# The second layer's sorted expert rounds: second weights and biases of all experts on chip, picked by a TensorE register, and the first transfers issued in the router's stage

**Trace summary.** The page is one execution under the profiler, slowest core; times in us unless marked ns, Lnnn a source line. Parts: engine busy times, 40 slices in busy tenths (PEclk is TensorE's granted clock), DMA queues, the critical chain, the costliest instruction groups (busy, mean ns, idle before and its releaser), DMA issues. The chain is left out here.

```text
span 1006.1 us, 12036 instructions
## 1 busy us (share of the span) xinstructions
PE 579.5 (58%) x3286; PEld 464.1 (46%) x3287; DVE 590.3 (59%) x1846; ACT 385.6 (38%) x1050; POOL 422.4 (42%) x472
## 2 busy tenths in 40 slices
PE   1960447489954208572164036759973432999965
PEld 0420344377743107461031033647753322899965
DVE  2489356599954406354859971529997447344423
ACT  3565467444425005352621036431113411455522
POOL 2005345287733235363512020259972112676621
PEclk9985557799985558796578557969996555899987
DMA  5700000000000049792000000000000100999924
GB/s 212 183 1 0 1 0 1 0 1 2 1 2 1 16 119 282 239 313 86 0 0 0 0 1 0 1 0 1 1 1 0 43 0 26 345 332 322 317 98 123
DMA packets 48290, 77.23 MB, mean 77 GB/s; under 512 B 5416, under 2 KB 29488, under 8 KB 48096
## 3 DMA queue, kind: packets, MB, share of 16 engines
q1 hardware_dynamic: 43088, 61.44, 19.5%
q0 software_dynamic: 4848, 10.75, 3.3%
q10 hardware_dynamic: 288, 4.28, 1.1%
HBM read 61.58 MB, written 14.87 MB: 76 GB/s over the span
## 5 line engine op out<-in xcount | busy, mean ns | idle before, releaser
L221 POOL TENSOR_TENSOR RSTD<-VPE,MHALF 128x4 f32<-128x4 f32 x72 | 82.0, 1139 | 282.4 <-DVE VPE L175 282.4
L257 PE MATMUL PS<-W,XNW 128*128 128x128 f32 x128 | 34.0, 419 | 188.2 <-ACT XNW L242 102.9
L257 PEld LDWEIGHTS PS<-W,XNW 128*128 128x128 f32 x128 | 22.4, 212 | 197.3 <-ACT XNW L242 186.0
L2020 DVE SCALAR_TENSOR_TENSOR x_GG<-PS,x_W,x_GE 128x128 f32<-128x128 f32 x156 | 43.9, 344 | 67.5 <-ACT x_GE L1986 67.5
L1942 PE MATMUL PS<-x_XT,x_W 128*128 128x128 f32 x624 | 78.8, 282 | 0.0
L1942 PEld LDWEIGHTS PS<-x_XT,x_W 128*128 128x128 f32 x624 | 75.6, 198 | 0.0
L242 ACT ACTIVATE XNW<-X,NMR,RSTD 128x128 f32<-128x128 f32 x128 | 52.7, 482 | 37.9 <-POOL NMR L223 37.9
L1986 ACT ACTIVATE x_GE<-PS,x_W 128x128 f32<-128x128 f32 x156 | 44.5, 368 | 50.5 <-PE PS L1942 50.5
L1700 POOL TENSOR_TENSOR h_PR<-h_QK 128x1024 f32<-128x1024 f32 x32 | 61.0, 1928 | 6.6 <-ACT h_QK L1671 6.6
L1640 PE MATMUL PS<-h_PR,W 128*128 128x256 f32 x256 | 61.4, 394 | 1.3 <-POOL h_PR L1700 1.3
L1640 PEld LDWEIGHTS PS<-h_PR,W 128*128 128x128 f32 x256 | 47.8, 194 | 14.8 <-POOL h_PR L1700 5.2
(11 more groups left out here) (392 smaller groups left out, 1726.8 us busy)
## 6 DMA issues: line engine op xcount, KB each, us to landing
x_W<-in_l3w SPq DMA_DIRECT2D x39, 512.0 KB, 4.5
m_WE<-in_l1w SPq DMA_DIRECT2D x46, 321.0 KB, 4.2
x_W<-in_l3w SPq DMA_DIRECT2D x39, 260.0 KB, 6.2
W<-in_pack ACTq DMA_DIRECT2D x1, 3603.5 KB
b_rows<-ZERO SPq DMA_DIRECT2D x1, 2967.0 KB, 18.1
m_XB<-b_rows SPq DMA_DIRECT2D x23, 129.0 KB, 4.0
x_YR<-y_rows SPq DMA_DIRECT2D x8, 256.0 KB, 5.0
s_rows<-ZERO SPq DMA_DIRECT2D x1, 1518.0 KB, 8.3
```

What stands on the lines that cost most here:

```text
L221: c.nc.gpsimd.tensor_tensor(c.RSTD[:, sl, :], c.VPE[:, sl, :], c.MHALF[:, 0:GT], ALU.pow).then_inc(c.rstd_ready, 1)
L257: last = c.nc.tensor.transpose(bank[:, P * j:P * j + P], c.XN[:, GT * g + j, :], c.w("ident"))
L2020: nc.vector.scalar_tensor_tensor(GG[i % 2][:, k, :], x1_bank[i % 2][:, NSL * k:NSL * k + NSL], W2[i % NB][:, KC * D + k:KC * D + k + 1], G ...
```

**Starting point.**

| | us |
|---|---|
| time, median of 3 runs | 1012.74 (1009.22 to 1016.6) |
| the profiled execution's own time | 1007.96 |
| its span in the trace | 1006.1 |
| first round, first and last row transfer issued at | 371.99 to 405.79 |
| second round's first row transfers issued at | 420.05 |
| last weight transfer issued at | 451.2 |

**Reference program.**

```python
def _L1_ffn_ref(x, gate_W, gate_b, W1, b1, W2, b2, ln_gamma, ln_beta):
    D, E, H, TOP_K, ALPHA = 128, 8, 256, 2, 0.5
    def _experts_all(x, W1, b1, W2, b2):
        h = jax.nn.relu(jnp.einsum('bld,edh->eblh', x, W1) + b1[:, None, None, :])
        return jnp.einsum('eblh,ehd->ebld', h, W2) + b2[:, None, None, :]
    ...
    gate_weights = softmax(jnp.einsum('bld,de->ble', x, gate_W) + gate_b)
    topk_vals, topk_idx = jax.lax.top_k(gate_weights, TOP_K)
    boost = x
    for i in range(TOP_K):
        eo = _selected_expert(boost, topk_idx[:, :, i], W1, b1, W2, b2)
        outs.append(eo)
        if i < TOP_K - 1:
            boost = boost + ALPHA * eo
    fused = sum(topk_vals[:, :, i:i + 1] * outs[i] for i in range(TOP_K))
    return _layer_norm(x + fused, ln_gamma, ln_beta)
```

**Patch.** The block loaded per tile shrinks to the first weights and first bias (258 columns of 128 rows). The second weights of all eight experts (`W2`, 1 MB) and the second biases (`B2`, one row per expert) are loaded once, in the router's stage. TensorE reads the tile's expert into a register of its own and picks the block with it: 32 of the 46 registers are loaded at the end of the router's stage, 14 at the start of the second round. The second bias becomes a matmul with one row, into the same accumulation; VectorE's addition and its tile `EO` go. SyncE issues the first five weight transfers in the router's stage. GpSimd's scatter may run eight transfers ahead instead of four.

```diff
-L1W = HID1 + 2 * 128 + 2 + 128
+L1W = HID1 + 2
...
+        W2, B2 = sb("W2", [P, E8, 2, D]), sb("B2", [1, E8, D])
+        SC = 8
+        EARLY = 32
+        experts = []
+
+        def expert_number(e, j):
+            return e.value_load(s.expert[0:1, j // n, j % n:j % n + 1], min_val=0, max_val=E8 - 1)
...
+                @block.sync
+                def _(sp):
+                    sp.dma_start(W2[:, :, :, :], w2_dram).then_inc(w2_loaded, 16)
+                    sp.dma_start(B2[:, :, :], b2_dram).then_inc(w2_loaded, 16)
+                    sp.wait_ge(s.experts_ready, 1)
+                    for j in range(AHEAD):
+                        weights(sp, j)
...
                     slots_tensor(c, pe, s)
+                    pe.wait_ge(s.experts_ready, 1)
+                    experts.extend(expert_number(pe, j) for j in range(EARLY))
...
-                        if t >= 4:
-                            pool.wait_ge(scattered[t % 4], 16 * (t // 4))
+                        if t >= SC:
+                            pool.wait_ge(scattered[t % SC], 16 * (t // SC))
...
-                sp.wait_ge(s.experts_ready, 1)
-                for j in range(AHEAD):
-                    weights(j)
...
                         if j + AHEAD < total:
-                            weights(j + AHEAD)
+                            if j + AHEAD >= NB:
+                                sp.wait_ge(h_ready, 2 * (j + AHEAD - NB + 1))
+                            weights(sp, j + AHEAD)
...
                 def down(j):
+                    e = experts[j]
                     if j >= 2:
-                        pe.wait_ge(e_ready, j - 1)
+                        pe.wait_ge(y_ready, j - 1)
+                    nc.tensor.matmul(y_bank[j % 2][:, 0:D], w("ones", rows=1), B2[0:1, bass.ds(e, 1), :].rearrange("p o d -> p (o d)"),
+                                     start=True, stop=False)
                     for k in range(2):
                         pe.wait_ge(h_ready, 2 * j + k + 1)
                         last = nc.tensor.matmul(y_bank[j % 2][:, 0:D], HT[j % 2][:, k, :],
-                                                WE[j % NB][:, W2_AT + D * k:W2_AT + D * k + D], start=(k == 0), stop=(k == 1))
+                                                W2[:, bass.ds(e, 1), k, :].rearrange("p o d -> p (o d)"),
+                                                start=False, stop=(k == 1))
                     last.then_inc(y_made, 1)
 
+                pe.wait_ge(w2_loaded, 32)
                 for r in range(2):
+                    if r == 1:
+                        experts.extend(expert_number(pe, j) for j in range(EARLY, total))
...
-                    v.wait_ge(y_made, j + 1)
-                    tt(eo[:, :], y_bank[j % 2][:, 0:D], WE[j % NB][:, B2_AT:B2_AT + D], ALU.add).then_inc(e_ready, 1)
                     v.wait_ge(j_ready, j + 1)
                     stt(AT2[j % NY][:, :], goal, -1.0, IJ[j % 2][:, :], ALU.add, ALU.add)
-                    v.wait_ge(e_ready, j + 1)
+                    v.wait_ge(y_made, j + 1)
```

More of the change, by code:

```diff
@@ L60, with program @@
 FIRST_W = PACK["wr"][0]
-def program(nc, x_in, pack, b2s, l1w, l3w1, l3w2, out):
+def program(nc, x_in, pack, b2s, l1w, l1w2, l1b2, l3w1, l3w2, out):
     ctx = ExitStack()
@@ L113, in program @@
             l1_attn(c, front)
-        l1_ffn(c, l1w)
+        l1_ffn(c, l1w, l1w2, l1b2)
         l2_attn(c)
@@ L1165, in clear_rows, with l1_ffn @@
                      c.ZERO[:, 0:width].unsqueeze(1).to_broadcast([P, n, width])).then_inc(c.rows_cleared, 16)
-def l1_ffn(c, w_dram):
+def l1_ffn(c, w_dram, w2_dram, b2_dram):
     nc, w, PS = c.nc, c.w, c.PS
@@ L1184, in l1_ffn, with weights @@
         AT1 = sb("AT1", [P, N], U32)
-        row_ready, at_ready, scattered = sem("row_ready"), sem("at_ready"), [sem(f"scattered{i}") for i in range(4)]
+        WE = [sb(f"WE{i}", [P, L1W]) for i in range(NB)]
+        W2, B2 = sb("W2", [P, E8, 2, D]), sb("B2", [1, E8, D])
+        w_loaded, w2_loaded = [sem(f"w_loaded{i}") for i in range(NB)], sem("w2_loaded")
+        SC = 8
+        row_ready, at_ready, scattered = sem("row_ready"), sem("at_ready"), [sem(f"scattered{i}") for i in range(SC)]
+        EARLY = 32
+        experts = []
+        def expert_number(e, j):
+            return e.value_load(s.expert[0:1, j // n, j % n:j % n + 1], min_val=0, max_val=E8 - 1)
+        def weights(sp, j):
+            e = expert_number(sp, j)
+            sp.dma_start(WE[j % NB][:, :], w_dram[bass.ds(e, 1), :, :].rearrange("o p f -> p (o f)"))\
+                .then_inc(w_loaded[j % NB], 16)
         with ExitStack() as ctx1:
@@ L1210, in _ @@
                     for t in range(N):
-                        if t >= 4:
-                            pool.wait_ge(scattered[t % 4], 16 * (t // 4))
+                        if t >= SC:
+                            pool.wait_ge(scattered[t % SC], 16 * (t // SC))
                         nc.gpsimd.indirect_dma_start(c.s_rows[:, :], bass.IndirectOffsetOnAxis(AT1[:, t:t + 1], 0),
-                                                     c.XNW[:, t, :], None).then_inc(scattered[t % 4], 16)
+                                                     c.XNW[:, t, :], None).then_inc(scattered[t % SC], 16)
                 @block.vector
@@ L1232, in _ @@
                     slots_experts(c, v, s)
-        WE = [sb(f"WE{i}", [P, L1W]) for i in range(NB)]
         XB = [sb(f"XB{i}", [P, BW]) for i in range(NX)]
@@ L1237, in l1_ffn @@
         HT = [sb(f"HT{i}", [P, 2, NSL]) for i in range(2)]
-        EO = [sb(f"EO{i}", [P, D]) for i in range(2)]
         YS = [sb(f"YS{i}", [P, BW]) for i in range(NY)]
@@ L1241, in l1_ffn @@
         Y = sb("Y", [P, N, D])
-        w_loaded = [sem(f"w_loaded{i}") for i in range(NB)]
         x_loaded = [sem(f"x_loaded{i}") for i in range(NX)]
         y_put = [sem(f"y_put{i}") for i in range(NY)]
-        x_turned, x_copied, h_made, h_ready, y_made, j_ready, e_ready, y_ready = (sem(n_) for n_ in (
-            "x_turned", "x_copied", "h_made", "h_ready", "y_made", "j_ready", "e_ready", "y_ready"))
+        x_turned, x_copied, h_made, h_ready, y_made, j_ready, y_ready = (sem(n_) for n_ in (
+            "x_turned", "x_copied", "h_made", "h_ready", "y_made", "j_ready", "y_ready"))
         turn_bank, h_bank, y_bank = (PS[0], PS[1]), (PS[2], PS[3]), (PS[4], PS[5])
@@ L1250, in l1_ffn @@
         last_put = lambda k, upto: uses(max(j for j in range(upto) if j % NY == k), NY)
-        W2_AT, B1_AT, B2_AT = HID1, HID1 + 2 * D, HID1 + 2 * D + 2
+        B1_AT = HID1
         with nc.Block() as block:
@@ L1254, in _ @@
             def _(sp):
[L1255 to L1260, removed]
                 def rows(j):
@@ L1267, in rows @@
                     sp.dma_start(XB[j % NX][:, 0:width], src[NSL * i:NSL * i + NSL, :]).then_inc(x_loaded[j % NX], 16)
-                sp.wait_ge(s.experts_ready, 1)
-                for j in range(AHEAD):
-                    weights(j)
                 for r in range(2):
                     if r == 0:
-                        for k in range(4):
-                            sp.wait_ge(scattered[k], 16 * (N // 4))
+                        for k in range(SC):
+                            sp.wait_ge(scattered[k], 16 * (N // SC))
                     else:
@@ L1358, in _ @@
                     r, i = divmod(j, n)
-                    x, y, eo = XB[j % NX], YS[j % NY], EO[j % 2]
+                    x, y, eo = XB[j % NX], YS[j % NY], y_bank[j % 2][:, 0:D]
                     goal = x[:, NEXT:NEXT + 1] if r == 0 else x[:, 2 * D + 1:2 * D + 2]
@@ L1366, in _ @@
                         nc.vector.tensor_copy(y[:, 2 * D:2 * D + 2], x[:, GATE2:GATE2 + 2])
-                    v.wait_ge(y_made, j + 1)
-                    tt(eo[:, :], y_bank[j % 2][:, 0:D], WE[j % NB][:, B2_AT:B2_AT + D], ALU.add).then_inc(e_ready, 1)
                     v.wait_ge(j_ready, j + 1)
                     stt(AT2[j % NY][:, :], goal, -1.0, IJ[j % 2][:, :], ALU.add, ALU.add)
-                    v.wait_ge(e_ready, j + 1)
+                    v.wait_ge(y_made, j + 1)
                     if r == 0:
-                        stt(y[:, 0:D], eo[:, :], 0.5, x[:, 0:D], ALU.mult, ALU.add)
-                        stt(y[:, D:2 * D], eo[:, :], x[:, GATE1:GATE1 + 1], x[:, 0:D], ALU.mult, ALU.add).then_inc(y_ready, 1)
+                        stt(y[:, 0:D], eo, 0.5, x[:, 0:D], ALU.mult, ALU.add)
+                        stt(y[:, D:2 * D], eo, x[:, GATE1:GATE1 + 1], x[:, 0:D], ALU.mult, ALU.add).then_inc(y_ready, 1)
                     else:
-                        stt(y[:, 0:D], eo[:, :], x[:, 2 * D:2 * D + 1], x[:, D:2 * D], ALU.mult, ALU.add).then_inc(y_ready, 1)
+                        stt(y[:, 0:D], eo, x[:, 2 * D:2 * D + 1], x[:, D:2 * D], ALU.mult, ALU.add).then_inc(y_ready, 1)
         base, nv0 = c.n_front, c.n_var
@@ L2092 @@
     out = nc.dram_tensor("out", (NT_TILES, P, D), F32, kind="ExternalOutput").ap()
```

(8 more changed lines are left out.)

**Estimate beforehand.** The prediction took SyncE's issue of two transfers per tile, every 1.57 us, to keep bounding the rounds. Savings of 5.0 + 1 + 2.5, about 8.5 us, with register loads nearly hidden, gave 1004.5 us, range 995 to 1016.

**Effect.** New time over old: 1.0516, so slower.

The changed kernel takes 1065.1 us (1060.31 to 1067.65, 4 runs), the kernel before 1011.71 us on the same chip: a ratio of 1.0516, with a 95% interval of 1.0458 to 1.0573. It is 5% slower; 1004.5 us was forecast, with a range of 995 to 1016 us.

The account below looks back on a forecast made before the run.

Parts of the forecast that it names:

- the bias product adds perhaps 0.2 us, which fits under the beat: Second layer's sorted rounds, TensorE: about 1.05 us busy per tile plus perhaps 0.2 us stays below SyncE's 1.57 us.
- The way to the slower side: Rounds: register arithmetic for three run-time addresses lifts TensorE's tile to 2.0 us, about 1023 us; slower by over 1%: 0.18.
- The sum for all the rest: Router's stage and rounds: 5.0 + 1 + 2.5, about 8.5 us saved.
- 5.0 from the first weight transfers: Router's stage: first five weight transfers move to where SyncE is idle while GpSimd scatters, 5.0 us off the path.
- 1 from the tiles: Rounds: tiles ran at 1.6 us, expected near 1.57 us, so 46 of them give back about 1 us.
- 2.5 from the drains: End of each round: faster landings shorten the drain, 1 to 1.5 us at each of two, entered as 2.5.
- SyncE's beat of 1.57 us: Rounds: SyncE issues one weight and one row transfer per tile every 1.57 us; smaller transfers leave this work unchanged.
- nearly hidden: Router's stage: TensorE's first 32 register loads, about 0.6 us each, take 20 us, ending about when GpSimd's scatter does.

**Why the prediction was wrong.**

The main cause, stated outright: the second bias was added by a matmul with one row, between matmuls with 128 rows. Around it TensorE's weight loads pause for 0.22 us twice per tile, and TensorE's granted clock stays at 0.50, the 1.2 GHz level, through both rounds, so that a tile takes 2.94 us. With that one product widened to 128 rows, all else of the change kept, the kernel took 1000.7 us instead of 1065.1; put alone into the kernel before, the one-row product made it 1073.0 us instead of 1008.9.

- **The step that failed: "the bias product adds perhaps 0.2 us, which fits under the beat".** The beat is the 1.57 us at which SyncE issues a tile's two transfers. The 0.2 us took the full clock for granted and left the product's one row out. At the full clock a product of 128 rows does cost that: 1.22 us per tile against 1.00. With one row the tile went to 2.94 us, 1.37 us over the beat. 46 tiles times 1.37 us is 63 us; less the 8.2 us that the change saves with the product over 128 rows, 55 us are left, and the medians differ by 53.4 us.
- **Most of that is the clock.** At 0.50 a tile takes 2.94 us with the one-row product and 2.35 us with the product over 128 rows, 0.59 us less. From 2.35 us the higher clock takes the 128-row tile to 1.22 us. Had the clock risen with the one row, the tile would have taken about 1.22 + 0.59 = 1.81 us at most (an estimate from these figures, with the 0.59 us not shortened by the clock), 0.24 us over the beat, or 11 us in all. Before the change the clock rose within the first tiles of a round. These are 2 us stretches of the kernel before; TensorE ran without a pause at 0.50, and then was granted the full clock:

```profile
377.00:379.00 2.00, 2.00 (x11) 2.00 (x11) 0.00 (x0) 1.39 (x5) 0.00 (x0) 0.50 0.81 210
379.00:381.00 2.00, 2.00 (x18) 2.00 (x17) 1.61 (x9) 1.09 (x5) 0.59 (x1) 0.87 0.80 233
381.00:383.00 2.00, 2.00 (x20) 2.00 (x20) 2.00 (x13) 1.58 (x6) 1.39 (x3) 1.00 0.86 182
```

  I read the granted clock as given, although a low one nearly doubles every term of TensorE's: 1.92 us per tile against 1.00 before the change.
- **The way to the slower side was named, but by the wrong mechanism.** I feared register arithmetic at the run-time addresses, at 152 ns or more per instruction, and 1023 us. It takes 46 ns on TensorE's sequencer and is hidden: with fixed addresses and the one-row product kept the kernel still took 1062.6 us, and with the bias on VectorE it took 1003.6 us with fixed and 1004.4 us with run-time addresses.
- **The sum for all the rest held, but two of its terms did not.** I had forecast 8.5 us less: 5.0 from the first weight transfers, 1 from the tiles, 2.5 from the drains, while SyncE's beat of 1.57 us stays the bound however much smaller the transfers get. With the bias product of 128 rows the median fell by 8.2 us (1008.9 to 1000.7; the ratio's interval allows 5 to 11), with the bias on VectorE, where a weight transfer stays at 193 KB, by 4.7 us. In the trace with 128 rows the first row transfer is issued at 367.19 (371.99 before), 4.8 us earlier. The beat is 1.57 us again, but the tiles gave nothing: the first round's row transfers take 33.1 us (33.8 before) and the second's 33.0 us (31.6). The drains gave twice what I had put down: the gap between the rounds is 10.7 us (14.3), and the last scatter is issued 7.4 us behind the last row transfer (8.7). That the parts add up to 9 us is in part luck. The gaps shrank together with the landings of rows and weights, 2.4 to 2.5 us (medians) instead of 3.9 to 4.2; that the one made the other is not shown.
- **TensorE's register loads were hidden in the first round, not in the second.** I had called them nearly hidden. The 32 early ones run from 344.5 to 365.6 us in the changed kernel, while GpSimd's last scatter is issued at 363.3 and the first rows are asked for at 366.8. The 14 at the start of the second round are not hidden: with 128 rows the rows had landed at 413.20, the register loads ran until 415.4, and the first transpose ran at 415.60, 2.4 us behind the rows. I had left this out.

The Trainium skill, "TensorEngine Tiling (Array Packing)", section "Key Properties", says that changing the array's tiling mode drains TensorE, and its section "When to Use Tiling" gives a contraction of 32 the mode of four row tiles. The pauses agree: 0.22 us on both sides with 1 row and with 32, none with 128. The trace does not show the mode itself, so that the drain is the reason for the pauses is argued, not shown. The page says nothing of the clock.

The Trainium skill, "TensorE: Matmul & The Clock Gate", in the table "Why this matters for your kernels", says that a single product with 32 rows takes the same time as one with 128. For the weight loads of the product itself the trace roughly agrees: 308 ns (median) with 32 rows, and 334 ns for 128-row loads at the same clock. For a product in a stream of 128-row ones the measurement decides otherwise: with nothing changed but the rows, 32 to 128, the tile fell from 2.94 to 2.35 us at the low clock and to 1.22 us once the clock had risen.

Open: whether the pauses or the low product itself keeps the clock down. No run separates them, but the kernel before has a stretch near its end that bears on it. There 16 products with 8 rows (line 2055) run one behind another from 979.14 to 986.03 us without a pause between them, and products with 128 rows (line 2062) follow:

```profile
979.14 6.89 PEld L2055 LDWEIGHTS PS<-W2S,x_SHT 8*128 8x128 f32 x32 [9.05 <-issue]
986.26 9.24 PEld L2062 LDWEIGHTS PS<-x_YR,x_DG 128*128 128x128 f32 x64 [0.22 <-issue]
```

```profile
983.00:985.00 2.00, 2.00 (x11) 2.00 (x11) 0.00 (x0) 0.00 (x0) 0.00 (x0) 0.50 1.04 283
989.00:991.00 2.00, 2.00 (x13) 2.00 (x13) 0.89 (x4) 0.00 (x0) 0.00 (x0) 0.62 0.00 1
```

The clock stood at 0.50 for all of the 8-row products and rose only behind them, among the 128-row ones (1.00 from 991 us on). So pauses are not needed for a low clock under a busy TensorE. The same 0.22 us stands where 8 rows give way to 128.

Products with 64 rows were not tried in the rounds. In an earlier stage of the kernel before, groups of eight 64-row weight loads stand between 128-row ones (line 753, 269.79 to 270.31 us for one of them), the next loads start 0.12 us later, and the clock is 1.00 from 264 to 276 us; whether 64 rows would do for the bias is open.

**What to carry to other kernels.**

Don't put a matmul of few rows (1 and 32 were measured) between matmuls of 128 rows in a stream that TensorE sets; spread its operand over 128 rows (here a bias in every row, times 1/128), or leave the addition to the engine that has room for it. Cost a new matmul by its shape on both sides, and ask what it does to the granted clock: a term that looked like 0.2 us per tile, hidden under the beat, was worth 64 us over the 46 tiles. And when a transfer shrinks, look first at what paces its issue: here the queue's beat of 1.57 us per tile stayed, and more than a third less DMA load bought 0.7 us in the first round's tiles and nothing in the second's.

**What the runs showed of the hardware.**

- A float32 product of 1 or of 32 rows between products of 128 rows: gaps of 0.22 us in the weight loads before and behind it, and a granted clock of 0.50 for all 149 us of the rounds (changed kernel), although TensorE had hardly another gap within a round. I had expected neither.
- Products of 8 rows one behind another, without a gap, in the kernel before: the clock stayed at 0.50 for their 6.9 us, and rose among the 128-row products behind them.
- A busy share of 1.00 in the profile doesn't mean a full clock: from 390 to 400 us the changed kernel has 10.00 us busy at 0.50 and 40 matmul instructions (11 to a tile), where the kernel before, from 395 to 405 us, had 6.51 us busy at 1.00 and 51 (9 to a tile).
- TensorE's register loads of a value from on-chip memory took 301 ns (median) plus 146 ns of register work; a run-time address in a matmul's operand took 46 ns on its sequencer, with no lost time that the runs could measure.
